# A state-space block and a mixture of experts on one core: hand-written engine orders made anew, softplus rounding moved to ACT, small norm work moved to DVE

## The chip, the core and the metric

The kernel runs on one core of a Trainium2 chip. A core has five engines that each work through their own instructions in order and meet only at semaphores: PE (TensorE, matmul), DVE (VectorE), ACT (ScalarE), POOL (GpSimd) and SP (SyncE), which here only issues DMA transfers. The metric is the device time of one execution in microseconds; less is better. All data are float32 in and out.

## The reference

The input x is one sequence of 2048 tokens of 128 features. Two residual blocks follow, each behind a layer norm whose scale and shift come from a small conditioning vector:

```python
mod = (_silu(L0_c) @ L0_wmod).reshape(...)         # sa, ca, ga, sb, cb, gb
h = _layernorm(x) * (1 + ca) + sa
x = x + ga * ssm(h)
h = _layernorm(x) * (1 + cb) + sb
x = x + gb * moe(h)
```

The first block is a state-space model: a causal convolution of four taps per feature and silu give xc; delta = softplus(xc Wd + bd), B = xc Wb, C = xc Wc with 16 states; then over time

```python
decay = jnp.exp(A[None] * dt[:, :, None])
h = decay * h + dt[:, :, None] * xt_[:, :, None] * bt[:, None, :]
y = jnp.einsum('bdn,bn->bd', h, ct)
```

and y times sigmoid(h Wg + bg) goes through Wo. The second block has 8 experts of width 256. All are computed for every token: silu(h w0) * (h w1), then wo, weighted by a softmax over the two largest of 8 gate logits (zero for the others). The sums over experts are taken in one accumulation.

## The kernel before

**Chunks.** The 2048 tokens are cut into five chunks, SZ = (256, 512, 512, 512, 256). The 128 x 16 states make 2048 rows, which are 16 groups of 128 partitions (8 features by 16 states). For each chunk and group, a broadcast DMA brings the delta and delta*xc rows of 8 features to 128 partitions.

**Pieces.** All work is cut into pieces named kind:chunk, and the dictionary ORDER (line 56) has a written-out list of pieces for each of SP, PE, ACT, DVE and POOL, and one, bank, that gives the order in which the three PSUM banks p_dve are taken. "lin:0*2" means the next two lin pieces of chunk 0. The function pieces() expands a list, and each engine's block runs over it and emits what the kind asks for, with its waits. In the text, "scan 2.12" is piece number 12 of kind scan in chunk 2. The kinds that matter:

- stat1, stat2: the norm's statistics, on DVE, then on POOL (lines 638 to 653) four small operations: eps added to the variance, the mean negated, power -0.5, mean times that. tok1 and tok2 on ACT apply them token by token, norm1 and norm2 transpose (PE) and evict (ACT).
- conv, gate, z, b, c: the convolution and the projections on PE, from 128x512 tiles; b has a PSUM bank of its own, p_b, and waits until all mix pieces of the chunk before are done. ACT evicts the others.
- z, exp, ln on ACT, sft and delta: softplus. sft on POOL (DVE for chunk 0) makes zu = (1 + e) - 1 in one instruction (line 657), zr + e, and their difference; delta on DVE joins it with ln(1 + e). dx on POOL multiplies by xc. dst and xst store both to DRAM, bc is one of the 16 broadcasts back, into one of six slots (ND = 6), tile pair.
- decay (ACT, exp of pair), mix (DVE, pair times p_b into a p_dve bank), scan (DVE, the recurrence, tile h; it frees the slot), hc (POOL, h times C), sum (PE, four hc per piece, into p_y).
- gated, attn: gate and output projection, x updated; then norm2, logits, eq, recip, top, route: the expert weights; wT their transposition (PE, ACT), wst their store, wb the broadcast of two experts' rows into wrow; h2w (POOL) the normed tokens times an expert's weight.
- up, lin, down: of 16 blocks of 128 hidden columns each, up is three PE passes over w0 (a high and a low part) and a silu on ACT; lin is w1 times h2w on PE and then, on DVE, times the silu; down is the matmul with wo into p_out. yT scales, transposes back, and adds to x; out stores.

```python
            def table(name):
                if loaded[0] != name:
                    act.preload_act_table_set(name)
                    loaded[0] = name
```

PE writes what ACT evicts to two banks p_act in turn, so a matmul for ACT waits until ACT has evicted the piece two turns before. The rings of silu_up and hid have four slots.

## Time and profile before

| | us |
|---|---|
| median of three runs | 314.31 |
| lowest, highest | 312.57, 315.57 |
| the profiled execution | 316.08 |
| its span, first to last instruction | 314.2 |
| mean granted TensorE clock in it | 0.911 |

The page of the profile gives one execution. Part 1 is each engine's busy time, the groups give instructions of one line and form with what they waited for, and the chain follows the last instruction back through what released each. Views by window cut the span where the reader chooses. PE stands for matmuls and PEld for weight loads beside them. A group's idle time is that of its engine just before its instructions, and costs something only where somebody waits for that engine.

### The profile page before, as it was taken

What the parts mean: (1) busy time and instruction counts of PE and PEld (TensorE: products, weight loads), DVE (VectorE), ACT (ScalarE), POOL (GpSimd) and SP (SyncE); (2) the same over time, 40 slices, a digit from 0 to 9 for tenths busy, and PEclk for the clock granted to TensorE, in tenths of its full rate; (3) what the DMA queues carried; (4) which work ended last, traced back from release to release, by engine and by line L of the source; (5) the groups of instructions that cost most, each with busy time, mean ns of one, the idle gap of its engine ahead of it and who ended that gap; (6) DMA issues with size and microseconds to landing.
All of it is one profiled execution on the core that took longest, in us unless ns stands there. A gap on an engine that the chain in (4) does not pass through costs nothing.

```text
span 314.2 us, 3937 instructions
## 1 busy us (share of the span) xinstructions
PE 250.5 (80%) x935; PEld 139.1 (44%) x935; DVE 204.8 (65%) x413; ACT 203.0 (65%) x317; POOL 184.3 (59%) x226
## 2 busy tenths in 40 slices
PE   2559448615668879959499999799999899999995
PEld 2323212201333667624145554345565345555993
DVE  2861787794795867958278999784259694433432
ACT  1657957567962769863688988668558767361331
POOL 2677887894797766469617755693514594332210
PEclk9999796957655979989969999999999999999998
DMA  7907579999699955799925667960004870002300
GB/s 244 386 18 195 174 229 233 240 241 293 155 219 249 252 150 135 208 230 228 242 82 134 155 165 204 269 215 35 0 1 142 233 246 20 0 1 72 98 2 17
DMA packets 17959, 50.37 MB, mean 160 GB/s; under 512 B 2152, under 2 KB 3320, under 8 KB 17552
## 3 DMA queue, kind: packets, MB, share of 16 engines
q1 hardware_dynamic: 17936, 50.11, 58.7%
q8 instruction: 8, 0.13, 0.2%
q14 instruction: 15, 0.12, 0.1%
HBM read 46.90 MB, written 3.21 MB: 159 GB/s over the span
## 4 chain that ended last, share of the span: by engine, by line
PE 40%; DMA 20%; issue 12%; ACT 11%; POOL 8%; DVE 5%; SPq 1%; DVEq 0%; POOLq 0%; ACTq 0%
DMA pair<-delta_rows 18%; PE p_dve L837 11%; PE p_out L847 10%; ACT L334 5%; POOL hc L673 4%; PE p_act L828 4%; PE p_act L830 3%; PE p_act L829 3%; DVE h L586 2%; ACT silu_up L456 2%; PE p_act L768 2%; PE p_y L796 2%; POOL zu L657 1%; DMA hid<-in_mod 1%; ACT pair L429 1%
## 5 line engine op out<-in xcount | busy, mean ns | idle before, releaser
L673 POOL TENSOR_TENSOR hc<-h,cb 128x512 f32<-128x512 f32 (+1 forms) x80 | 85.2, 1074 | 31.4 <-DVE h L586 28.1
L628 DVE TENSOR_TENSOR hid<-silu_up,p_dve 128x512 f32<-128x512 f32 (+1 forms) x80 | 45.9, 576 | 62.2 <-PE p_dve L837 38.0
L429 ACT ACTIVATE pair<-pair,neg_a 128x512 f32<-128x512 f32 (+1 forms) x80 | 49.5, 633 | 46.2 <-DMA pair<-delta_rows 46.0
L837 PE MATMUL p_dve<-h2w,w 128*128 128x512 f32 (+1 forms) x160 | 71.6, 537 | 7.7 <-POOL h2w L715 7.7
L586 DVE TENSOR_TENSOR_SCAN h<-pair,h,p_dve 128x512 f32<-128x512 f32 (+1 forms) x64 | 73.2, 1144 | 1.7 <-DVE p_dve L571 0.7
L847 PE MATMUL p_out<-hid,wo 128*128 128x512 f32 (+1 forms) x160 | 70.9, 526 | 0.3
L334 ACT ACT_TABLE_LOAD x53 | 68.0, 1283 | 1.6 <-PEq L893 0.7
L715 POOL TENSOR_TENSOR h2w<-h,wrow 128x512 f32<-128x512 f32 (+1 forms) x40 | 42.3, 1061 | 38.0 <-PE p_dve L837 20.2
L456 ACT ACTIVATE silu_up<-p_act 128x512 f32<-128x512 f32 (+1 forms) x80 | 39.7, 510 | 37.4 <-PE p_act L830 30.8
L571 DVE TENSOR_TENSOR p_dve<-pair,p_b 128x512 f32<-128x512 f32 (+1 forms) x80 | 46.3, 579 | 17.6 <-DMA pair<-delta_rows 11.3
L828 PE MATMUL p_act<-h_hi,w_hi 128*128 128x512 f32 (+1 forms) x80 | 48.2, 602 | 9.1 <-ACT silu_up L456 8.8
L837 PEld LDWEIGHTS p_dve<-h2w,w 128*128 128x128 f32 x160 | 29.8, 201 | 29.1 <-issue 19.0
L847 PEld LDWEIGHTS p_out<-hid,wo 128*128 128x128 f32 x160 | 29.3, 195 | 16.6 <-issue 10.3
L828 PEld LDWEIGHTS p_act<-h_hi,w_hi 128*128 128x128 f32 x80 | 15.9, 199 | 31.0 <-ACT silu_up L456 19.4
L830 PE MATMUL p_act<-h_hi,w_lo 128*128 128x512 f32 (+1 forms) x80 | 29.1, 364 | 0.0
L829 PE MATMUL p_act<-h_lo,w_hi 128*128 128x512 f32 (+1 forms) x80 | 28.9, 361 | 0.0
L796 PE MATMUL p_y<-hc,const 128*32 128x512 f32 (+1 forms) x160 | 21.4, 612 | 6.6 <-POOL hc L673 6.6
L829 PEld LDWEIGHTS p_act<-h_lo,w_hi 128*128 128x128 f32 x80 | 16.2, 203 | 7.7 <-issue 7.0
L768 PE MATMUL p_act<-hT,diag 128*128 128x512 f32 (+1 forms) x32 | 16.0, 650 | 4.2 <-ACT hT L368 4.2
L363 ACT ACTIVATE xn<-x,shift,rstd 128x128 f32<-128x128 f32 x32 | 13.3, 483 | 8.2 <-POOL shift L653 8.1
L830 PEld LDWEIGHTS p_act<-h_hi,w_lo 128*128 128x128 f32 x80 | 16.1, 202 | 2.2
L761 PE MATMUL p_act<-const,xn 128*128 128x128 f32 x32 | 7.0, 344 | 8.6 <-ACT gth L376 3.6
(98 smaller groups left out, 234.0 us busy)
## 6 DMA issues: line engine op xcount, KB each, us to landing
pair<-delta_rows SPq DMA_DIRECT2D x48, 512.0 KB, 6.2
pair<-delta_rows SPq DMA_DIRECT2D x32, 256.0 KB, 3.9
wrow<-gate_rows SPq DMA_DIRECT2D x12, 512.0 KB, 7.0
wrow<-gate_rows SPq DMA_DIRECT2D x8, 256.0 KB, 3.8
h<-in_w SPq DMA_DIRECT2D x1, 1024.0 KB, 6.1
w<-in_w SPq DMA_DIRECT2D x1, 1024.0 KB, 9.8
wo<-in_wo SPq DMA_DIRECT2D x1, 1024.0 KB, 11.7
x<-in_x SPq DMA_DIRECT2D x1, 896.0 KB, 7.8
```

Source lines behind the costliest of these rows:

```text
L334: act.preload_act_table_set(name)
L429: nc.scalar.activation(slot, slot, ACT.Exp, scale=neg_a[:, g:g + 1]).then_inc(s["decayed"], 1)
L456: nc.scalar.activation(silu_up[:, n % NSU, 0:w], bank_[:, 0:w], ACT.Silu).then_inc(s["act_free"], 1)
L571: dve.tensor_tensor(bank_of(piece)[:, 0:w], dx_of(n, w), p_b[:, 0:w], ALU.mult).then_inc(s["mixed"], 1)
L586: dve.tensor_tensor_scan(h[:, k, 0:w], decay_of(n, w), bank_[:, 0:w], first, ALU.mult, ALU.add).then_inc(s["scanned"], 1)
L628: dve.tensor_tensor(hid[:, n % NU, 0:w], silu_up[:, n % NSU, 0:w], bank_[:, 0:w], ALU.mult).then_inc(s["multiplied"], 1)
L673: pool.tensor_tensor(hc[:, n % NHC, 0:w], h[:, k, 0:w], cb[:, c % 2, 0:w], ALU.mult).then_inc(s["hc_ready"], 1)
L828: pe.matmul(bank_[:, 0:w], w0_hi[:, cols], hi, start=True, stop=False)
L829: pe.matmul(bank_[:, 0:w], w0_hi[:, cols], lo, start=False, stop=False)
L830: pe.matmul(bank_[:, 0:w], w0_lo[:, cols], hi, start=False, stop=True).then_inc(s["act_full"], 1)
L837: pe.matmul(bank_[:, 0:w], w1[:, k * P:(k + 1) * P], h2w[:, e % NHW, 0:w], start=True, stop=True).then_inc(s["dve_full"], 1)
L847: pe.matmul(p_out[:, 0:w], wo[:, k, :], hid[:, n % NU, 0:w], start=(k == 0), stop=(k == NH - 1)).then_inc(s["down_done"], 1)
```

## The change

It has three parts.

1. All six lists of ORDER are written anew. The pieces are the same but for ten more on DVE (shift1 and shift2 of five chunks). A line or two of the lists, before and after:

```diff
-        dst:0 xst:0 bc:0*11 dst:1 bc:0 xst:1 bc:0*4 bc:1*11 dst:2 bc:1 xst:2 bc:1*4 bc:2*2 wst:0 bc:2 wb:0 bc:2 wb:0
+        dst:0 xst:0 bc:0*13 dst:1 xst:1 bc:0*3 bc:1*13 wst:0 bc:1 wb:0 bc:1 wb:0 xst:2 dst:2 wb:0 bc:1 bc:2*2 wb:0
```

2. For chunks 1 to 4, (1 + e) - 1 is made by two ACT instructions behind exp, and sft on POOL no longer makes it (chunk 0 stays on DVE).
3. Of the norm's four POOL operations only the power stays. DVE adds eps at the end of the statistics, and a new DVE piece, shift1 or shift2, makes -mean * rstd in one operation.

```diff
@@ act, kind exp
                     nc.scalar.activation(ze[:, 0:w], za[:, 0:w], ACT.Exp, scale=-1.0).then_inc(s["ze_ready"], 1)
+                    if c > 0:
+                        act.wait_ge(s["ze_ready"], c + 1)
+                        nc.scalar.activation(zu[:, 0:w], ze[:, 0:w], ACT.Identity, bias=1.0).then_inc(s["one_up"], 1)
+                        act.wait_ge(s["one_up"], c)
+                        nc.scalar.activation(zu[:, 0:w], zu[:, 0:w], ACT.Identity, bias=-1.0).then_inc(s["zu_ready"], 1)
@@ dve, statistics
+                own = slice(TILES[c], TILES[c + 1])
+                dve.wait_ge(s["stat" + q], TILES[c + 1])
+                dve.tensor_scalar(veps[:, int(q) - 1, own], mv[:, own, 1], EPS, None, ALU.add).then_inc(s["veps" + q], 1)
@@ dve, pieces
+                if kind in ("shift1", "shift2"):
+                    q = kind[5]
+                    mv, rstd, shift = (mv1, rstd1, shift1) if q == "1" else (mv2, rstd2, shift2)
+                    own = slice(TILES[c], TILES[c + 1])
+                    dve.wait_ge(s[f"rstd{q}_ready"], c + 1)
+                    dve.scalar_tensor_tensor(shift[:, own], mv[:, own, 0], -1.0, rstd[:, own], ALU.mult,
+                                             ALU.mult).then_inc(s["shift" + q], 1)
@@ pool, kinds stat1 and stat2
-                    pool.wait_ge(s["stat" + q], TILES[c + 1])
-                    pool.tensor_scalar(ve, mv[:, own, 1], EPS, None, ALU.add).then_inc(s["veps" + q], 1)
-                    pool.tensor_scalar(shift[:, own], mv[:, own, 0], -1.0, None, ALU.mult).then_inc(s["veps" + q], 1)
                     pool.wait_ge(s["pool_set"], 1)
-                    pool.wait_ge(s["veps" + q], 2 * (c + 1))
-                    pool.tensor_tensor(rstd[:, own], ve, mhalf[:, 0:J], ALU.pow).then_inc(s[f"rstd{q}_ready"], 1)
-                    pool.wait_ge(s[f"rstd{q}_ready"], c + 1)
-                    pool.tensor_tensor(shift[:, own], shift[:, own], rstd[:, own], ALU.mult).then_inc(s["shift" + q], 1)
+                    pool.wait_ge(s["veps" + q], c + 1)
+                    pool.tensor_tensor(rstd[:, own], veps[:, int(q) - 1, own], mhalf[:, 0:J],
+                                       ALU.pow).then_inc(s[f"rstd{q}_ready"], 1)
@@ pool, kind sft
-                    pool.tensor_scalar(zu[:, 0:w], ze[:, 0:w], 1.0, 1.0, ALU.add, ALU.subtract).then_inc(s["zu_ready"], 1)
```

PE's loop also gets a kind "fill", which no list uses.

Three places of the orders follow. The names are those of the kernel; line numbers differ a little between the two.

On ACT, where chunk 2's decays end, before. The first two pair rows are decays 2.15 and 3.0, the next are 3.1 and 3.2 together, and 3.3; silu_up is up 1.3, then 1.4 and 1.5:

```order
L429 ACTIVATE pair<-pair,neg_a 128x512
L414 ACTIVATE zl<-ze 128x256
L429 ACTIVATE pair<-pair,neg_a 128x512
L334 ACT_TABLE_LOAD
L456 ACTIVATE silu_up<-p_act 128x512
L334 ACT_TABLE_LOAD
L429 ACTIVATE pair<-pair,neg_a 128x512 x2
L334 ACT_TABLE_LOAD
L456 ACTIVATE silu_up<-p_act 128x512 x2
L334 ACT_TABLE_LOAD
L429 ACTIVATE pair<-pair,neg_a 128x512
L334 ACT_TABLE_LOAD
```

After. The pair rows are decays 2.12 and 2.13, then 2.14, then 2.15, 3.0 and 3.1; the four silu_up are ups 1.6 to 1.9:

```order
L423 ACTIVATE pair<-pair,neg_a 128x512 x2
L416 COPY cb<-p_act 128x512
L423 ACTIVATE pair<-pair,neg_a 128x512
L323 ACT_TABLE_LOAD
L450 ACTIVATE silu_up<-p_act 128x512 x4
L323 ACT_TABLE_LOAD
L423 ACTIVATE pair<-pair,neg_a 128x512 x3
L323 ACT_TABLE_LOAD
L365 ACTIVATE gth<-p_act,cvec 128x512
```

Before, decays of chunk 3 stand between the silus of ups 1.3 to 1.6; after, ups 1.0 to 1.9 all stand ahead of decay 2.15. ACT has 53 table loads before and 45 after; between decay 2.0 and decay 3.0 there are 6 before and 10 after.

On PE, around b:2 (p_b is written by it; p_act by up, p_dve from h2w by lin, p_out by down, p_y by sum), before:

```order
L828 MATMUL p_act<-h_hi,w_hi 128x256
L829 MATMUL p_act<-h_lo,w_hi 128x256
L830 MATMUL p_act<-h_hi,w_lo 128x256
L796 MATMUL p_y<-hc,const 32x512 x4
L784 MATMUL p_b<-xc,wb_rep 128x512
L837 MATMUL p_dve<-h2w,w 128x256 x2
L847 MATMUL p_out<-hid,wo 128x256
```

After:

```order
L843 MATMUL p_dve<-h2w,w 128x256
L834 MATMUL p_act<-h_hi,w_hi 128x256
L835 MATMUL p_act<-h_lo,w_hi 128x256
L836 MATMUL p_act<-h_hi,w_lo 128x256
L853 MATMUL p_out<-hid,wo 128x256
L843 MATMUL p_dve<-h2w,w 128x256 x3
L853 MATMUL p_out<-hid,wo 128x256 x2
L843 MATMUL p_dve<-h2w,w 128x256
L853 MATMUL p_out<-hid,wo 128x256 x2
L790 MATMUL p_b<-xc,wb_rep 128x512
```

Before, six ups and no lin or down of chunk 0 stand ahead of b:2, and sum 1.2 is just ahead of it. After, ten ups, ten lins and nine downs do, of which four ups and all lins and downs stand behind sum 1.2.

On SP, the store of chunk 1's gate rows (gate_rows<-wT) among the broadcasts of chunk 2, before; the pair rows ahead of it are broadcasts 2.7 to 2.12 (one, then five):

```order
L311 DMA pair<-delta_rows 128x1x1024
L302 DMA delta_rows<-dx 128x512
L311 DMA pair<-delta_rows 128x1x1024 x5
L314 DMA gate_rows<-wT 8x512
L311 DMA pair<-delta_rows 128x1x1024
L322 DMA wrow<-gate_rows 128x1024
```

After; the eight ahead of it are 2.2 to 2.9:

```order
L311 DMA wrow<-gate_rows 128x512
L300 DMA pair<-delta_rows 128x1x1024 x8
L303 DMA gate_rows<-wT 8x512
L300 DMA pair<-delta_rows 128x1x1024
L311 DMA wrow<-gate_rows 128x1024 x2
```

Before, thirteen broadcasts of chunk 2 stand ahead of this store, after, ten. The new list also has dst:3 and xst:3 behind the last broadcast of chunk 2 and delta:4 behind gated:3 on DVE, where before all of them stood among the broadcasts and scans of chunk 2, and yT:3 directly ahead of yT:4.

## Rows read from the trace of the kernel before

**Rows 1.** Page, part 1: busy us (share of the span) x instructions
```profile
PE 250.5 (80%) x935; PEld 139.1 (44%) x935; DVE 204.8 (65%) x413; ACT 203.0 (65%) x317; POOL 184.3 (59%) x226
```

**Rows 2.** View of windows, cut at b:2, b:3 and b:4; last: PEclk, DMA share, GB/s
```profile
0.00:32.00 32.00, 17.22 (x43) 9.62 (x43) 15.58 (x63) 18.34 (x35) 17.73 (x33) 1.00 0.61 211
32.00:54.00 22.00, 12.47 (x45) 4.80 (x46) 17.44 (x32) 16.30 (x32) 19.11 (x22) 0.77 0.70 212
54.00:94.50 40.50, 21.90 (x80) 9.79 (x78) 31.81 (x48) 29.61 (x45) 31.16 (x33) 0.70 0.95 229
94.50:160.40 65.90, 54.05 (x212) 33.23 (x213) 46.10 (x82) 43.53 (x65) 43.53 (x48) 0.86 0.83 203
160.40:228.10 67.70, 64.73 (x231) 32.61 (x231) 50.00 (x88) 51.53 (x72) 40.95 (x43) 0.99 0.53 144
228.10:310.30 82.20, 79.73 (x328) 48.83 (x326) 43.49 (x102) 43.18 (x70) 31.79 (x49) 1.00 0.25 78
310.30:314.20 3.90, 0.41 (x2) 0.20 (x2) 0.42 (x1) 0.47 (x1) 0.00 (x0) 0.79 0.10 34
```

**Rows 3.** Timeline of DVE and ACT, end of chunk 2's scans: start us, us
```profile
142.95 1.27 DVE L586 TENSOR_TENSOR_SCAN h<-pair,h,p_dve 128x512 f32<-128x512 f32 x1
...
154.34 0.72 ACT L429 ACTIVATE pair<-pair,neg_a 128x512 f32<-128x512 f32 x1 [1.60 <-DMA pair<-delta_rows]
...
155.07 1.28 ACT L334 ACT_TABLE_LOAD   x1
...
156.37 1.09 ACT L456 ACTIVATE silu_up<-p_act 128x512 f32<-128x512 f32 x2
...
157.05 0.69 DVE L628 TENSOR_TENSOR hid<-silu_up,p_dve 128x512 f32<-128x512 f32 x1 [5.28 <-issue]
...
159.08 1.27 DVE L586 TENSOR_TENSOR_SCAN h<-pair,h,p_dve 128x512 f32<-128x512 f32 x1
```

**Rows 4.** Groups by line and form: busy us, mean ns | idle before
```profile
L334 ACT ACT_TABLE_LOAD x53 | 68.0, 1283 | 1.6 <-PEq L893 0.7
...
L657 POOL TENSOR_SCALAR zu<-ze 128x512 f32<-128x512 f32 x3 | 5.8, 1938 | 0.8 <-ACT ze L407 0.8
...
L407 ACT ACTIVATE ze<-zbuf 128x512 f32<-128x512 f32 x3 | 1.9, 619 | 0.0
...
L647 POOL TENSOR_SCALAR veps<-mv 128x4 f32<-128x4 f32 x6 | 1.4, 234 | 3.3 <-DVE mv L493 2.9
...
L618 DVE TENSOR_TENSOR gt<-const,topi 128x16 f32<-128x16 f32 x4 | 0.5, 170 | 0.1
```

**Rows 5.** Timeline of POOL and DVE: two products at one time
```profile
146.35 1.28 POOL L673 TENSOR_TENSOR hc<-h,cb 128x512 f32<-128x512 f32 x1
...
146.63 1.28 DVE L563 TENSOR_TENSOR delta<-zl,zbuf 128x256 f32<-128x256 f32 x1
```

**Rows 6.** Timeline of DVE, PE and POOL: scan 1.11, b:2, the first h2w
```profile
85.45 1.28 DVE L586 TENSOR_TENSOR_SCAN h<-pair,h,p_dve 128x512 f32<-128x512 f32 x1
...
94.50 2.04 PE L784 MATMUL p_b<-xc,wb_rep 128*128 128x512 f32 x2 [0.49 <-DVE p_dve L571]
...
96.59 0.73 POOL L715 TENSOR_TENSOR h2w<-h,wrow 128x256 f32<-128x256 f32 x1 [1.67 <-DMA wrow<-gate_rows]
```

**Rows 7.** Chain that ended last, 277 to 283 us: start us, us, what
```profile
278.32 0.23 PE p_act L829
...
278.79 0.86 PE p_dve L837 x2
```

**Rows 8.** Timeline of ACT, POOL and DVE: gates of chunk 1, its first h2w and lin
```profile
127.40 0.57 ACT L450 COPY wT<-p_act 8x512 f32<-8x512 f32 x1 [0.48 <-PE p_act L818]
...
137.43 1.26 POOL L715 TENSOR_TENSOR h2w<-h,wrow 128x512 f32<-128x512 f32 x1 [3.01 <-DMA wrow<-gate_rows]
...
140.92 0.69 DVE L628 TENSOR_TENSOR hid<-silu_up,p_dve 128x512 f32<-128x512 f32 x1 [2.93 <-PE p_dve L837]
```

More of the change, by code:

```diff
@@ L62 @@
+        bc:2*8 wst:1 bc:2 wb:1*2 bc:2*5 dst:3 xst:3 wb:1 bc:3*5 wb:1 bc:3*8 wst:2 bc:3 wb:2*2 bc:3*2 wb:2*2 dst:4
+        xst:4 bc:4*9 out:0 wst:3 bc:4*2 wb:3 out:1 bc:4*5 wb:3*3 wst:4 out:2 wb:4*4 out:3 out:4""",
     "pe": """
[L63 to L65 removed]
@@ L119 @@
[L119 to L125 removed]
+        norm1:0 z:0 b:0 proj:0 c:0 norm1:1 gate:0 conv:1 z:1 c:1 sum:0 gate:1 norm1:2 sum:0 conv:2 b:1 sum:0 z:2 sum:0
```

124 lines of the change are left out of this document (58 added, 66 removed).

## The prediction

> **What bounds the kernel now.** I read the page first [rows 1]: PE is busy 250.5 us of a span of 314.2, and the next engine, DVE, 204.8; none fills the span. So the question is when PE has work, and the view of windows answers it [rows 2]. I cut it where the matmul for B of a chunk (piece b) runs, because all mixing of that chunk waits for it. In the first 94.5 us PE is busy 51.6 us, little more than half of each stretch, at a granted clock of 0.77 and 0.70 in the second and third. From b:2 (94.5) to b:3 (160.4) it is busy 54.1 of 65.9. Behind b:3 it is busy 64.7 + 79.7 = 144.4 of 149.9 us at a clock of 0.99 and 1.00: there PE is the bound, and its order is nearly gapless. Between 54.0 and 94.5 the DMA share is 0.95: chunk 1 is bound by its broadcasts.
>
> So the end stands at: time of b:3, plus PE's work behind it, plus 3.9 us for the last eviction and store. Chunk 2's scans decide when b:3 can run, since it overwrites the bank that the mixes of chunk 2 read. The third view is the timeline of that place [rows 3]. Scan 2.12 ends at 144.2 and frees the slot for the pair of chunk 3's third group (3.2). This lands, and ACT does the decay 3.2 at 154.34. Only then does it load a table (1.28 us) and do silu of up 1.4 and 1.5, which stood behind that decay; DVE's lin 1.4 at 157.05 had sat 5.28 us for them, and behind it in DVE's order wait the last mix and scan 2.15 (159.08). A scan of chunk 2 thus waits for a broadcast of chunk 3. That is a loop through three orders, not a lack of any engine.
>
> **The change part by part.**
>
> *Table loads.* Each change of kind on ACT costs 1.283 us [rows 4]; there are 53 before and 45 after, so ACT loses 8 x 1.283 = 10.3 us. But between decay 2.0 and decay 3.0 I count 6 before and 10 after, 5.1 us more, and the saving lies behind b:3. ACT is not the bound there; I take 1 us of the end for it, out of the 149.9 - 144.4 = 5.5 us that PE is not busy. Bounds: 0 to 5.
>
> *Softplus rounding on ACT.* It removes POOL's 128x512 scalar operation of 1938 ns for three chunks and the half size for one: 3 x 1.94 + 1.0 = 6.8 us of POOL. It adds two Identity passes on ACT. None stands in the trace; the nearest row is exp on the same tile, 619 ns, so 3 x 2 x 0.62 + 2 x 0.41 = 4.5 us of ACT. The chain from exp to delta loses about 1.9 us on POOL and gains 1.2 us on ACT. For chunk 1, delta is on the way to the first broadcast, but it now stands behind seven scans of chunk 0, where it was behind five. I take 0; bounds -1.5 to +2.
>
> *Norms.* Three small POOL operations of each of ten norms go (0.23 us for the eps [rows 4], the other two alike: some 7 us in all), two DVE ones come. The nearest rows are DVE's 128x16 comparison of two SBUF operands, 0.17 us, so 20 x 0.17 = 3.4 us of DVE, and a trip DVE-POOL-DVE takes the place of four steps on POOL. On the path to tok2 this is between -0.5 and +0.5 us. I take 0. DVE has about 20 us idle in each stretch behind 94.5, which hides it; the shift does stand in DVE's order, so a late power on POOL would hold the scans behind it.
>
> There is a row that speaks against this piece. DVE's delta of 128x256 took 1.28 us at 146.63, ending 0.28 us after the POOL product that had begun at 146.35 [rows 5]; the lin of 128x512, twice the columns but with one operand in PSUM, takes 0.69 [rows 3]. The Trainium skill, page "SBUF — State Buffer", section "Who interferes with whom", says that a DVE instruction with two SBUF inputs and a GpSimd instruction that reads SBUF exclude each other for the whole of one instruction. The row agrees. The new shift has two SBUF inputs (mean and rstd). From rows: each shift may wait up to one 128x512 POOL product, 1.28 us; ten give 12.8 us of DVE at most, and for the three norms of chunks 1 to 3 on the feed-forward's way 3.8 us. That is rival (d).
>
> *Setup.* Conv:0 no longer has proj:0 inside it, and exp:0 stands ahead of c:0: about 1 us earlier for the first delta. Chunk 1 is paced by the DMA share of 0.95 and by its own delta, so I give this nothing at the end.
>
> *Chunk 0's feed-forward moves ahead of b:2.* Before, six up pieces and no lin or down stand ahead of b:2. After, 10 up, 10 lin and 9 down do, and the first h2w stands behind hc 1.11 on POOL. Scan 1.11 ends at 86.7 [rows 6]; hc takes 1.3, the first h2w 0.73 (as at 96.59), so lin starts at 88.8. At full clock a lin or down of 512 columns takes 0.86 us and each of up's three passes 0.23 [rows 7], half for chunk 0's 256 columns. Behind that point: 19 x 0.43 + 4 x 3 x 0.115 = 9.6 us, and at 1.2 GHz twice that, 19.1. So b:2 runs between 98.4 and 107.9, against 94.5. The clock of this stretch was 0.70, with PE half idle; now it has work in it. I take 99.5: 5 us late. Bounds +2 (chunk 1 loses part of the stall of its scans) to +13.
>
> *From b:2 to b:3.* DVE was busy 46.1 of 65.9 us. What leaves: lins of chunk 0 that now lie ahead, net 1.9 us of DVE work by counting pieces; the loop. ups 1.0 to 1.9 now stand ahead of decay 2.15, so the eight lins ahead of scan 2.15 need no pair of chunk 3. From the end of scan 2.12 (144.2) to the start of 2.15 (159.1) are 14.9 us, holding three mixes and four lins of about 0.68, two scans of 1.27 and a delta of 1.28, 8.6 us of DVE work: 6.3 go. Third, wT:1 stood behind decay 2.10 and its store behind 13 broadcasts; the copy was at 127.40 and the first h2w of chunk 1 at 137.43, after 3.01 us of POOL waiting for wrow [rows 8]. Now it stands behind decay 2.4 and ten broadcasts, and the 2.9 us that DVE waited for the first lin of chunk 1 go.  The stage: 65.9 - 1.9 - 6.3 - 2.9 = 54.8. Floor: about 47 us, 16 mixes and scans at 1.96 (31.4), 14 lins and the small work of chunk 1. So b:3 at 99.5 + 54.8 = 154.3 against 160.4: -6.1.
>
> *Behind b:3.* What PE has left there changes little. Of chunk 1 there are 4 up, 2 lin fewer and 1 down more (-4 x 0.69 - 2 x 0.86 + 0.86 = -3.6); but gate:3, a fourth sum of chunk 2, and norm1, conv and z of chunk 4 now lie behind: priced by columns 0.86 + 1.0 + 0.43 + 4 x 0.43 + 0.43 = +4.4. Net +0.8. delta:4 moves from among the scans of chunk 2 to behind gated:3. Its store and first broadcast then come after chunk 3's scans; but before, chunk 4 had to wait for b:4 (228.1) anyway, so I count 0 (up to +8 below). yT:3 and its store move from the start of chunk 4's feed-forward to just ahead of yT:4: 0 to 1, I take 0.5, beside the last store in the 3.9 us.
>
> **Sum**, against the profiled execution (316.08 us; span 314.2, 1.9 around it): -6.1 + 0.8 - 1.0 + 0.5 = -5.8, so 310.3. The median of the three runs, 314.31, lies 1.8 lower: 308.5.
>
> **The rivals.** A measurement of this kernel tells about 1% (3.1 us) from no change.
> (a) Slower: b:2 late. PE does the added pieces at 1.2 GHz, b:2 runs at 107.9, 13.4 late; chunk 2 shortens by 11.1; b:3 at 162.7, +2.3, then +0.8 + 0.5, and the 1 us of the loads does not come because runs of four equal pieces make PE wait for its three banks: some 1.5 us more. +5.1, so 319. It decides from b:2 past 106. For: the clock of 0.70. Against: the added work itself keeps PE busy.
> (b) Back to even: chunk 4 late. delta:4 behind gated:3 makes sum:4 arrive when PE has nothing else; PE idles 5 to 8 us behind b:3, 308.5 + 5.5 = 314. For: chunk 4's first broadcast now follows chunk 3's last scan by a store and a landing. Against: PE has all of chunk 2's and 3's feed-forward to do meanwhile.
> (c) More: chunk 2 reaches its floor of 47 us instead of 54.8, and b:2 comes at 97: b:3 at 144 to 147, 7 to 10 ahead of the forecast's 154.3: about 300. For: of the 19.8 us that DVE idles there I took out only 6.3 + 2.9, and the rest may go too. Against: four more table loads in that stage.
> (d) The port: each of three shifts costs the feed-forward chain 1.28 and DVE its wait: +3.8, so 312.3. It is the rule of the Trainium skill told above, by [rows 5].
> Chances: forecast 0.42, (a) 0.17, (b) 0.15, (c) 0.20, (d) 0.06. The range 298 to 318 reaches to (c) and most of the way to (a) and is to hold 8 in 10. Faster by over 1%: 0.37 of the forecast's 0.42, (c)'s 0.20 and 0.03 of the rest, 0.60; same 0.22, mostly (b) and (d); slower 0.18, (a) and a little of (b).
>
> **What would show it.** In the changed kernel's profile: 45 table loads; b:2 between 97 and 103 and clock above 0.75 between 54 and 94; no lin of chunk 1 ahead of scan 2.15 that waits for a silu behind a pair; b:3 near 154; PE busy over 95% from there; scan 4.0 not before PE has run out of chunk 3. Wrong if b:2 is past 106, if scans of chunk 2 still step by over 3.6 us, or if PE has gaps of several us behind b:3.

## The result, and the profile after

The changed kernel takes 286.48 us in the median of four runs (284.78 to 286.53), against 314.48 for the kernel before in four (312.57 to 315.57). The ratio is 0.9103, with a 95% interval of 0.9047 to 0.9158: 9% faster. The forecast was 308.5 us and its range ended at 298. The sign was right; the size and the range were wrong. The profiled execution took 286.44 us, its span 284.7, so 29.5 us less span than before, where the steps of the forecast came to 5.8.

Part 1 of the page of the changed kernel answers to [rows 1]:

```profile
PE 239.3 (84%) x935; PEld 134.4 (47%) x935; DVE 204.7 (72%) x433; ACT 194.9 (68%) x317; POOL 168.0 (59%) x192
```

PE is busy 11.2 us less with the same 935 matmuls, because more of them ran at the higher clock (the mean of a lin's matmul is 510 ns, before 537); the span lost 29.5. So most of the gain is idle time of PE. The view of windows, cut at about the same places of the work as [rows 2] (the first scan, a little ahead of scan 1.0, then b:2, b:3, b:4 and the last matmul), says where. Columns: stretch, its length, busy us (instructions) of PE, PEld, DVE, ACT, POOL, then granted clock, DMA share, GB/s:

```profile
0.00:27.00 27.00, 14.73 (x41) 8.66 (x41) 12.84 (x62) 15.27 (x29) 8.14 (x13) 0.94 0.73 245
27.00:49.50 22.50, 12.87 (x42) 4.62 (x42) 17.20 (x34) 18.60 (x33) 17.57 (x21) 0.62 0.82 226
49.50:90.40 40.90, 27.79 (x122) 16.27 (x122) 37.02 (x66) 32.16 (x53) 31.74 (x35) 0.75 0.96 225
90.40:136.50 46.10, 40.95 (x166) 22.70 (x165) 40.75 (x76) 38.91 (x59) 33.12 (x34) 1.00 0.89 225
136.50:197.20 60.70, 58.99 (x227) 29.90 (x226) 52.13 (x92) 45.85 (x69) 44.11 (x43) 1.00 0.77 192
197.20:280.90 83.70, 83.55 (x342) 52.05 (x340) 44.39 (x105) 43.71 (x77) 33.32 (x48) 1.00 0.30 85
```

| stage | before | after | difference | forecast |
|---|---|---|---|---|
| start to b:2 | 94.5 | 90.4 | -4.1 | +5.0 |
| b:2 to b:3 | 65.9 | 46.1 | -19.8 | -11.1 |
| b:3 to the last matmul | 149.9 | 144.4 | -5.5 | +0.3 with the 0.5 of the tail |
| behind it | 3.9 | 3.8 | -0.1 | 0 |

Two thirds of the gain lie between b:2 and b:3. The rows of before are one execution, and at 316.08 us it was slower than all four timed ones, so a few of the 29.5 us are scatter; kernels below with the old order show how much. DVE's row there says of what it is made: before it was busy 46.1 of 65.9 us and idle 19.8 [rows 2]; now it is busy 40.75 of 46.1 and idle 5.35. Idle time gave 14.4 us, work that left the stage 5.4.

The timeline of the same place as [rows 3], the end of chunk 2's scans, on ACT and DVE of the changed kernel:

```profile
122.38 0.72 ACT L423 ACTIVATE pair<-pair,neg_a 128x512 f32<-128x512 f32 x1 [2.29 <-DMA pair<-delta_rows]
...
130.03 1.28 ACT L323 ACT_TABLE_LOAD   x1
131.33 1.09 ACT L450 ACTIVATE silu_up<-p_act 128x512 f32<-128x512 f32 x2
134.23 1.30 ACT L450 ACTIVATE silu_up<-p_act 128x512 f32<-128x512 f32 x2 [1.81 <-PE p_act L836]
135.55 1.28 ACT L323 ACT_TABLE_LOAD   x1
...
132.68 0.69 DVE L632 TENSOR_TENSOR hid<-silu_up,p_dve 128x512 f32<-128x512 f32 x1 [1.23 <-PE p_dve L843]
...
135.08 1.27 DVE L590 TENSOR_TENSOR_SCAN h<-pair,h,p_dve 128x512 f32<-128x512 f32 x1
```

The silus at 131.33 and 134.23 no longer stand behind a decay whose pair is in flight. The lin at 132.68 waits 1.23 us, for PE, where the one at 157.05 sat 5.28 [rows 3], and scan 2.15 runs at 135.08. Over the whole kernel, ACT's wait for broadcasts fell to a quarter, and between b:2 and b:3 from 18.3 to 3.6 us. First the row of before from the view of waits (us in total, times, longest), then the group of after (idle before it at the end):

```profile
ACT pair L429 <- DMA pair<-delta_rows: 46.0, 34, 4.3
```

```profile
L423 ACT ACTIVATE pair<-pair,neg_a 128x512 f32<-128x512 f32 (+1 forms) x80 | 47.1, 628 | 10.6 <-DMA pair<-delta_rows 10.4
```

### The profile page after: what moved, and what is told of

It is laid out like the page before. It is cut to its first block, busy times and chain, and to the rows that moved or that the text cites. A ratio compares the mean times of both kernels' runs of the same rounds, so it can differ in the third digit from the quotient of the medians.

```text
span 284.7 us, 3924 instructions
## 1 busy us (share of the span) xinstructions
PE 239.3 (84%) x935; PEld 134.4 (47%) x935; DVE 204.7 (72%) x433; ACT 194.9 (68%) x317; POOL 168.0 (59%) x192
## 4 chain that ended last, share of the span: by engine, by line
PE 49%; POOL 3%; ACT 3%; DVE 3%; issue 3%; DVEq 0%; POOLq 0%; ACTq 0%
PE p_out L853 16%; PE p_dve L843 15%; PE p_act L834 4%; PE p_act L836 4%; PE p_act L835 4%; PE p_y L802 3%; POOL hc L671 1%; ACT L323 1%; DVE h L590 1%; PE p_dve L810 1%; PE p_dve L817 1%; ACT pair L423 1%; PE p_act L793 1%; PE p_dve L859 1%; ACT xn L352 1%
## 5 line engine op out<-in xcount | busy, mean ns | idle before, releaser
L671 POOL TENSOR_TENSOR hc<-h,cb 128x512 f32<-128x512 f32 (+1 forms) x80 | 82.8, 1059 | 25.1 <-DVE h L590 21.0
L590 DVE TENSOR_TENSOR_SCAN h<-pair,h,p_dve 128x512 f32<-128x512 f32 (+1 forms) x64 | 71.3, 1136 | 6.1 <-issue 4.9
L450 ACT ACTIVATE silu_up<-p_act 128x512 f32<-128x512 f32 (+1 forms) x80 | 39.7, 511 | 44.7 <-PE p_act L836 39.6
L843 PE MATMUL p_dve<-h2w,w 128*128 128x512 f32 (+1 forms) x160 | 63.1, 510 | 2.0 <-POOL h2w L713 1.2
L853 PE MATMUL p_out<-hid,wo 128*128 128x512 f32 (+1 forms) x160 | 63.4, 512 | 0.0
L323 ACT ACT_TABLE_LOAD x45 | 57.7, 1283 | 1.5 <-PEq L899 0.7
L423 ACT ACTIVATE pair<-pair,neg_a 128x512 f32<-128x512 f32 (+1 forms) x80 | 47.1, 628 | 10.6 <-DMA pair<-delta_rows 10.4
L575 DVE TENSOR_TENSOR p_dve<-pair,p_b 128x512 f32<-128x512 f32 (+1 forms) x80 | 44.1, 576 | 7.6 <-DMA pair<-delta_rows 3.6
L834 PE MATMUL p_act<-h_hi,w_hi 128*128 128x512 f32 (+1 forms) x80 | 40.7, 509 | 1.9 <-ACT silu_up L450 1.6
L843 PEld LDWEIGHTS p_dve<-h2w,w 128*128 128x128 f32 x160 | 28.9, 189 | 22.2 <-issue 15.1
L802 PE MATMUL p_y<-hc,const 128*32 128x512 f32 (+1 forms) x160 | 20.5, 589 | 9.9 <-POOL hc L671 9.8
L651 POOL TENSOR_TENSOR rstd<-veps,mhalf 128x4 f32<-128x4 f32 (+1 forms) x10 | 9.0, 899 | 21.3 <-DVE veps L490 21.3
```

What stands on the lines that cost most here:

```text
L423: nc.scalar.activation(slot, slot, ACT.Exp, scale=neg_a[:, g:g + 1]).then_inc(s["decayed"], 1)
L450: nc.scalar.activation(silu_up[:, n % NSU, 0:w], bank_[:, 0:w], ACT.Silu).then_inc(s["act_free"], 1)
L575: dve.tensor_tensor(bank_of(piece)[:, 0:w], dx_of(n, w), p_b[:, 0:w], ALU.mult).then_inc(s["mixed"], 1)
L590: dve.tensor_tensor_scan(h[:, k, 0:w], decay_of(n, w), bank_[:, 0:w], first, ALU.mult, ALU.add).then_inc(s["scanned"], 1)
L671: pool.tensor_tensor(hc[:, n % NHC, 0:w], h[:, k, 0:w], cb[:, c % 2, 0:w], ALU.mult).then_inc(s["hc_ready"], 1)
L834: pe.matmul(bank_[:, 0:w], w0_hi[:, cols], hi, start=True, stop=False)
```

## The experiments

My theory was: the gain is the orders', above all that ACT no longer waits for a pair of chunk 3 ahead of the silus which chunk 2's lins need. The rivals: the gates of chunk 1 alone; the start, where POOL's products had held DVE; the code; and a gain that lies behind b:3. The first two experiments split orders from code, the others take these one by one.

Each ratio is to the kernel before on the same chip, with its 95% interval. The kernel before took between 310.5 and 314.5 us, depending on the chip, and yT3_early (below) has the changed kernel's own time within 0.2% but a ratio 1.6% higher. So kernels of different chips are not told apart by their ratios to better than that. Line numbers shift by a few between kernels.

**Which part: orders or code.** code_only has the changed code under the orders of before, with the ten shift pieces put in; orders_only has the new orders and the code of before.

```diff
code_only, DVE
-        rep:0 diag:0 stat1:0 mods:0 fold:0 conv:0*3 proj:0 conv:0 stat1:1 stat1:2 stat1:3 sft:0 stat1:4 delta:0
+        rep:0 diag:0 stat1:0 mods:0 shift1:0 fold:0 conv:0*3 proj:0 conv:0 stat1:1 stat1:2 shift1:1 stat1:3 sft:0
+        stat1:4 delta:0 shift1:2 shift1:3 shift1:4 mix:0*3 scan:0 mix:0 scan:0 mix:0 scan:0 mix:0 scan:0 mix:0 scan:0
```

> The changed kernel's code (rounding on ACT, eps and shift on DVE) under the orders of before; the new shift pieces stand behind the next statistics, for chunks 1 to 4 of norm 1 behind delta:0. Theory A (the orders bring the gain): within 1% of before, 312 to 317 us. Theory B (relief of POOL and shorter norm and softplus chains bring a good part): 300 to 308 us.

> The new orders with the code of before (POOL makes the rounding and all four norm operations; no shift pieces). Theory A: 285 to 291 us, at most 4 us over the changed kernel. Theory B: 293 to 302 us, since POOL is 13.5 us busier in an order measured without that work.

code_only: 316.10 us, 1.0101 (1.0051 to 1.0151). orders_only: 287.61 us, 0.9240 (0.9154 to 0.9326). The orders make the gain; under the old orders the code alone costs 1%. Its first scan started at 33.8 us, 2.4 later than before, and its convolution 1.4 later, waiting for the first transposed tile. The place that I gave shift1:0 has a part in this: it stands behind mods:0, and ran at 9.22 us. In the changed kernel it stands ahead of mods:0 and ran at 7.12, and the first tok1 was earlier than before (7.32 us, before 7.78). So the 1% is no measure of the code by itself. Timelines of DVE, code_only and after:

```profile
9.22 0.15 DVE L519 SCALAR_TENSOR_TENSOR shift<-mv,rstd 128x2 f32<-128x2 f32 x1
```

```profile
7.12 0.16 DVE L508 SCALAR_TENSOR_TENSOR shift<-mv,rstd 128x2 f32<-128x2 f32 x1 [0.91 <-POOL rstd L651]
```

Two more take the halves of the code under the new orders. norms_only has the rounding back on POOL, rounding_only has the norm's steps back on POOL and no shifts.

```diff
norms_only, ACT and POOL
-                    if c > 0:
-                        nc.scalar.activation(zu[:, 0:w], ze[:, 0:w], ACT.Identity, bias=1.0).then_inc(s["one_up"], 1)
-                        nc.scalar.activation(zu[:, 0:w], zu[:, 0:w], ACT.Identity, bias=-1.0).then_inc(s["zu_ready"], 1)
...
+                    pool.tensor_scalar(zu[:, 0:w], ze[:, 0:w], 1.0, 1.0, ALU.add, ALU.subtract).then_inc(s["zu_ready"], 1)
rounding_only, DVE
-        diag:0 stat1:0 shift1:0 rep:0 mods:0 fold:0 conv:0*4 stat1:1 shift1:1 sft:0 delta:0 proj:0 stat1:2 stat1:3
+        diag:0 stat1:0 rep:0 mods:0 fold:0 conv:0*4 stat1:1 sft:0 delta:0 proj:0 stat1:2 stat1:3 mix:0 scan:0 mix:0
```

> New orders, eps and shift of the norms on DVE as in the changed kernel, rounding of 1 + exp on POOL as before (POOL 6.8 us busier, ACT 4.5 us less). If the code's part of the gain, about 1.4% by orders_only, comes from the norms: 285 to 288 us. If it comes from the rounding: 288 to 291 us.

> New orders, rounding of 1 + exp on ACT as in the changed kernel, all four norm operations on POOL as before, no shift pieces. The counterpart of norms_only: 288 to 291 us if the norms carry the code's part, 285 to 288 us if the rounding does.

norms_only: 288.34 us, 0.9263 (0.9194 to 0.9332). rounding_only: 284.32 us, 0.9141 (0.9074 to 0.9208), faster than either range expected. These two ran on one chip, four executions each, and the slowest of the one (285.57) is under the fastest of the other (287.13): rounding on ACT with the norms on POOL is 1.4% faster than the opposite. On another chip best and yT3_early (below) differ in the norms alone, and the one with all norm steps on POOL is 0.4% faster, within the intervals. So moving the norm's steps brings nothing that can be told and may cost a little, and the rounding is what the code adds, about 1%. That figure is worked out from the two pairs; no pair on one chip has the rounding alone. The group of delta on DVE shows what the rounding takes away. First orders_only, then the changed kernel; the idle time before the group stands last:

```profile
L551 DVE TENSOR_TENSOR delta<-zl,zbuf 128x512 f32<-128x512 f32 (+1 forms) x5 | 3.3, 666 | 4.4 <-POOL zbuf L649 4.3
```

```profile
L567 DVE TENSOR_TENSOR delta<-zl,zbuf 128x512 f32<-128x512 f32 (+1 forms) x5 | 3.2, 648 | 1.3 <-ACT zl L408 0.6 <-POOL zbuf L659 0.5
```

**The loop, from both sides.** My theory was that the loop (scan 2.12, pair 3.2, decay 3.2, silu, lin, scan 2.15) is the largest single cost between b:2 and b:3. no_loop is the kernel before with only ups 1.3 to 1.5 taken ahead of decays 3.0 to 3.3 in ACT's list:

```diff
-        up:0*2 wT:1 up:0 decay:2*2 up:0 up:1*2 yT:0 up:1 decay:2 z:4 decay:2 exp:4 decay:2 ln:4 decay:3 up:1 decay:3*2
-        up:1*2 decay:3 up:1 decay:3*2 up:1 decay:3 up:1 gate:4 tok2:2 up:1*2 decay:3 norm2:2 decay:3*2 up:1*3 top:2
+        up:0*2 wT:1 up:0 decay:2*2 up:0 up:1*2 yT:0 up:1 decay:2 z:4 decay:2 exp:4 decay:2 ln:4 up:1*3 decay:3*4 up:1
+        decay:3*2 up:1 decay:3 up:1 gate:4 tok2:2 up:1*2 decay:3 norm2:2 decay:3*2 up:1*3 top:2 decay:3*2 up:1*2 wT:2
```

> The kernel before with one edit on ACT: ups 1.3, 1.4, 1.5 stand ahead of decays 3.0 to 3.3 instead of between them, so that the last scans of chunk 2 no longer wait for pairs of chunk 3. Theory L (the loop costs what I took out, 6.3 us): b:3 at 153 to 155 us and a time of 306 to 310 us. Theory M (the loop is one of many of its kind and its time is spent at the next wait): b:3 at 157 to 160, time 311 to 315 us.

309.64 us, 0.9895 (0.9849 to 0.9942); the time fits Theory L, and b:3, at 147.2, came earlier than either theory had it. Its windows from b:2 to b:3 and behind:

```profile
91.60:147.20 55.60, 48.62 (x211) 30.48 (x212) 45.12 (x82) 38.06 (x60) 41.40 (x47) 0.94 0.87 224
147.20:298.60 151.40, 143.53 (x550) 80.32 (x548) 93.66 (x190) 96.67 (x144) 74.71 (x94) 0.99 0.40 113
```

b:3 comes 13.0 us earlier than in [rows 2], 10.3 of it inside the stage. But the 65.9 us of [rows 2] are the longest that the old order of this stage took without a seam (below). In weights_late, code_only, new_to_27 and logits_late, which all keep the loop, the stage took 62.7, 65.2, 64.0 and 59.3 us. So taking the loop out is worth between 4 and 10 us of the stage, and the 10.3 is its upper end. The 2.9 us by which b:2 came earlier are scatter: nothing ahead of it was changed.

Of the 13.0 the span keeps only 9.4 (304.8 against 314.2), and this profiled execution, 306.77 us, was the fastest of ten; by medians 2.6 us are left. From b:3 to the end the old order takes 157.6 us here and 153.8 before. In logits_late, with b:3 at 154.9, it took 152.6. So a b:3 that is 5 us early was kept, and one that is 13 us early in part only.

loop_in_new puts the loop back into the changed kernel: three decays of chunk 3 stand ahead of the four silus.

```diff
-        wT:1 decay:2*4 ln:3 decay:2 up:1*4 yT:0 decay:2*2 tok1:4 up:1*2 decay:2*2 c:3 decay:2 up:1*4 decay:2 decay:3*2
-        gate:3 up:1 decay:3*3 up:1*4 decay:3 tok2:2 decay:3 norm2:2 up:1 top:2 decay:3*5 wT:2 up:2*2 yT:1 up:2*2
+        wT:1 decay:2*4 ln:3 decay:2 up:1*4 yT:0 decay:2*2 tok1:4 up:1*2 decay:2*2 c:3 decay:2*2 decay:3*3 up:1*4
+        gate:3 up:1 decay:3*2 up:1*4 decay:3 tok2:2 decay:3 norm2:2 up:1 top:2 decay:3*5 wT:2 up:2*2 yT:1 up:2*2
```

> The changed kernel with one edit on ACT: ups 1.6 to 1.9 stand behind decays 2.15, 3.0, 3.1 and 3.2 instead of ahead of 2.15. DVE's lins 1.6 and 1.7, which stand ahead of scan 2.15, then wait for a pair of chunk 3. It has two table loads fewer (43). Theory L (what counts is that no feed-forward piece stands behind a decay whose pair is still under way): b:3 5 to 12 us later, time 290 to 298 us. Theory T (table loads are what counts): 283 to 287 us.

299.32 us, 0.9601 (0.9520 to 0.9681). Its timeline of ACT, then DVE, at the place:

```profile
137.48 0.72 ACT L423 ACTIVATE pair<-pair,neg_a 128x512 f32<-128x512 f32 x1 [6.33 <-DMA pair<-delta_rows]
139.76 0.72 ACT L423 ACTIVATE pair<-pair,neg_a 128x512 f32<-128x512 f32 x1 [1.56 <-DMA pair<-delta_rows]
142.03 0.72 ACT L423 ACTIVATE pair<-pair,neg_a 128x512 f32<-128x512 f32 x1 [1.56 <-DMA pair<-delta_rows]
142.77 1.28 ACT L323 ACT_TABLE_LOAD   x1
144.07 1.08 ACT L450 ACTIVATE silu_up<-p_act 128x512 f32<-128x512 f32 x2
...
144.75 0.69 DVE L632 TENSOR_TENSOR hid<-silu_up,p_dve 128x512 f32<-128x512 f32 x1 [10.85 <-issue]
...
150.40 1.27 DVE L590 TENSOR_TENSOR_SCAN h<-pair,h,p_dve 128x512 f32<-128x512 f32 x1
```

This is what a loop looks like: ACT sits on pair after pair, 6.33 us for the first of chunk 3, and DVE, whose lin needs the silu behind them, sits 10.85 and scans nothing that would free a slot. The row names "issue" and not ACT, since what releases the lin is put down to nothing that the profile shows; one has to ask what stands ahead of the silu. The windows from b:2 to b:3 and behind:

```profile
90.30:149.60 59.30, 42.79 (x167) 24.01 (x166) 41.08 (x76) 41.08 (x62) 36.31 (x36) 0.91 0.82 200
149.60:291.60 142.00, 140.26 (x556) 80.28 (x555) 95.34 (x195) 85.10 (x139) 74.30 (x88) 1.00 0.45 121
```

b:2 is where it was (90.3), b:3 is 13.1 us later, and the end 13.0 us later (297.7 against 284.7). The stage is 59.3 us instead of 46.1; seven other kernels with the new order of this stage took 45.5 to 46.9, so these 13.2 us are far outside the scatter. It had 43 table loads, two fewer than the changed kernel, and lost all the same.

**The gates of chunk 1.** gates_late has wT:1 behind decay 2.9 (before 2.10, after 2.4) and its store behind thirteen broadcasts, as before.

```diff
SP
-        bc:2*8 wst:1 bc:2 wb:1*2 bc:2*5 dst:3 xst:3 wb:1 bc:3*5 wb:1 bc:3*8 wst:2 bc:3 wb:2*2 bc:3*2 wb:2*2 dst:4
+        bc:2*11 wst:1 bc:2 wb:1*2 bc:2*2 dst:3 xst:3 wb:1 bc:3*5 wb:1 bc:3*8 wst:2 bc:3 wb:2*2 bc:3*2 wb:2*2 dst:4
ACT
-        wT:1 decay:2*4 ln:3 decay:2 up:1*4 yT:0 decay:2*2 tok1:4 up:1*2 decay:2*2 c:3 decay:2 up:1*4 decay:2 decay:3*2
+        decay:2*4 ln:3 decay:2 wT:1 up:1*4 yT:0 decay:2*2 tok1:4 up:1*2 decay:2*2 c:3 decay:2 up:1*4 decay:2 decay:3*2
```

> The changed kernel with the gates of chunk 1 late again: wT:1 on ACT behind decay 2.9 instead of 2.4, and its store on SP behind 13 broadcasts of chunk 2 instead of 10, as before. If the earlier gates carry part of the stage from b:2 to b:3: h2w:1.0 at 124 to 128 instead of 117.8, b:3 4 to 8 us later, time 290 to 295 us. If there was slack: b:3 within 2 us of 136.5, time 286 to 288 us.

293.98 us, 0.9482 (0.9427 to 0.9537). Timeline of POOL (first h2w of chunk 1) and DVE (first lin), and the window of the stage:

```profile
125.37 3.71 POOL L713 TENSOR_TENSOR h2w<-h,wrow 128x512 f32<-128x512 f32 x3 [7.67 <-DMA wrow<-gate_rows]
...
128.87 0.69 DVE L632 TENSOR_TENSOR hid<-silu_up,p_dve 128x512 f32<-128x512 f32 x1 [9.09 <-PE p_dve L843]
```

```profile
92.10:145.70 53.60, 42.93 (x166) 23.51 (x165) 40.85 (x76) 39.09 (x59) 34.08 (x35) 0.94 0.83 207
```

The same row of the changed kernel:

```profile
117.81 2.49 POOL L713 TENSOR_TENSOR h2w<-h,wrow 128x512 f32<-128x512 f32 x2 [1.72 <-DMA wrow<-gate_rows]
```

The first h2w comes 7.6 us later, the stage is 53.6 us instead of 46.1, so 7.5 longer, and the span 9.1 (293.8). This profiled execution was the slowest of five; by medians the loss is 7.5 us against the changed kernel, 7.1 against yT3_early on the same chip. Early gates are a term of their own beside the loop.

**How far the new order must reach.** Four kernels with the changed code follow the new orders up to a time and the old ones behind it: 27 and 50 us, b:2 and b:3. Beside the cut no list is rearranged. The cut at 27, SP's list, against the list of before:

```diff
-        dst:0 xst:0 bc:0*11 dst:1 bc:0 xst:1 bc:0*4 bc:1*11 dst:2 bc:1 xst:2 bc:1*4 bc:2*2 wst:0 bc:2 wb:0 bc:2 wb:0
...
+        dst:0 xst:0 bc:0*13 dst:1 xst:1 bc:0*3 bc:1*13 wst:0 bc:1 wb:0 bc:1 wb:0 xst:2 dst:2 wb:0 bc:1 bc:2*2 wb:0
```

The line with + is how the new list begins; a cut takes as much of it as the time allows.

> The changed kernel's code; each engine follows the new order up to the point at which the changed kernel's trace stands at 27 us (just ahead of the first mix), then the order of before for what is left. If the gain of the start (first scan 27.1 against 31.4) is kept to the end: 309 to 311 us. If chunk 1's DMA pace or later waits swallow it: 313 to 316 us.

> As new_to_27, with the new order up to 50 us of the changed kernel's trace (end of chunk 0's scans). Chunk 1 then starts at 50.8 instead of 54.5. Theory A by stages: 309 to 312 us, as the start's gain alone; chunk 0's own order brings nothing more.

> As new_to_27, with the new order up to b:2 (about 90 us). b:2 at 90 to 91 as in the changed kernel. If the feed-forward of chunk 0 done ahead of b:2 is what opens chunk 2: 298 to 303 us. If chunk 2's own order is what counts: 307 to 311 us.

> As new_to_27, with the new order up to b:3 and gate:3 (about 138 us). If the gain is made by b:3 (160.4 to 136.5, 24 us) and PE is the bound from there under either order: 287 to 292 us. If the order behind b:3 brings its own part: 293 to 300 us.

| new orders up to | us | ratio (95%) | b:2 | b:3 |
|---|---|---|---|---|
| 27 us | 313.88 | 1.0024 (0.9962 to 1.0087) | 93.4 | 157.4 |
| 50 us | 310.56 | 0.9888 (0.9828 to 0.9948) | 89.9 | 151.1 |
| b:2 | 315.15 | 1.0061 (1.0002 to 1.0120) | 90.4 | 158.4 |
| b:3 | 308.05 | 0.9858 (0.9738 to 0.9977) | 90.1 | 135.7 |

Chunk 0's own order thus brings 1.4% (new_to_50 against new_to_27, on one chip), where I had expected nothing. Its b:2 says more. new_to_50 has the old order of chunk 1, without any lin or down of chunk 0 ahead of b:2, and b:2 stands where the changed kernel has it, although this profiled execution (311.78 us) was slower than the median. So the new orders up to 50 us make b:2's gain of 4.1 us, and what the new orders do in chunk 1 adds nothing to it. new_to_b2, at 315.15, is slower than either range expected. Timeline of PE in new_to_50:

```profile
89.86 1.10 PE L801 MATMUL p_b<-xc,wb_rep 128*128 128x512 f32 x2 [0.40 <-DVE p_dve L586]
```

The later hybrids are worse than they should be: a seam makes waits of its own. In new_to_b2 scan 2.0 starts at 104.3, because delta:3 stands first in what is left of DVE's old list. In new_to_b3 delta:4 stands there, for which nothing was ready. new_to_b3_seam moves what feeds chunk 4 along with it:

```diff
DVE
-        yT:0 delta:3 mix:2 lin:1 scan:2 mix:2*2 lin:1 scan:2*2 lin:1 mix:2 lin:1 mix:2 scan:2 lin:1 scan:2 delta:4
...
-        mix:3 scan:3 logits:2 eq:2 lin:1*2 mix:3 scan:3 lin:1 recip:2 mix:3 scan:3 mix:3 lin:1 scan:3 mix:3 lin:1
...
+        scan:3 logits:2 eq:2 lin:1*2 mix:3 scan:3 delta:4 lin:1 recip:2 mix:3 scan:3 mix:3 lin:1 scan:3 mix:3 lin:1
```

> new_to_b3 with the seam mended. In new_to_b3 delta:4 stood first in what was left of DVE's order, and DVE waited 14.6 us there for chunk 4's softplus, which is no property of either order. Here delta:4 stands behind scan 3.6, sft:4 and dx:4 behind hc 3.3 and 3.6, dst:4 and xst:4 behind bc 3.11. If PE is the bound behind b:3 under either order: 286 to 292 us. If the order of before costs more than its seam behind b:3: 296 to 304 us.

304.09 us, 0.9779 (0.9708 to 0.9849). The view of waits, for each the wait that the seam makes; first new_to_b3, then new_to_b3_seam:

```profile
DVE delta L573 <- POOL zbuf L665: 14.6, 1, 14.6
```

```profile
DVE yg L603 <- PE p_y L808: 14.4, 2, 11.8
```

One wait of 14.6 us went and one of 11.8 came, so these two runs show that b:3 at 136 is had by the new orders up to there, but not what the old order behind b:3 costs by itself. From b:3 to the end they take 170.4 and 166.0 us, the changed kernel 148.2. That split stays open.

**The start.** Before, POOL splits the weights of the first feed-forward while DVE convolves chunk 0. The new order has this behind. weights_late does only that, in the kernel before:

```diff
POOL
-        stat1:0 weights:0*4 stat1:1 bias:0 bias:1 dx:0 stat1:2 stat1:3 stat1:4 bias:2 hc:0 sft:1 hc:0*2 dx:1 hc:0
+        stat1:0 stat1:1 bias:0 bias:1 dx:0 stat1:2 stat1:3 stat1:4 weights:0*4 bias:2 hc:0 sft:1 hc:0*2 dx:1 hc:0
```

> The kernel before with one edit: POOL's four weights products (1.4 us each) stand behind stat1:4 instead of ahead of stat1:1. Theory P (two-operand DVE work and POOL products exclude each other): the conv taps fall from 0.95 to about 0.56 us each, delta:0 from 1.25 to 0.42, and the first scan starts at 27.5 to 29.5 us instead of 31.4. Theory Q (the start is set by the order of c:0, gate:0 and proj:0): taps stay at 0.95, first scan at 31 us. The whole changes by 0 to -4 us in P, not at all in Q.

313.26 us, 1.0030 (0.9987 to 1.0072): no gain. Its taps and delta fell as Theory P says; its first scan started 1.3 us earlier, at 30.1, less than Theory P had, and b:2 was back at 95.2. Timelines of DVE in the start, of before (with the POOL row beside it), of weights_late and of after; x2 and x3 are taps of the convolution, delta is chunk 0's:

```profile
10.81 1.90 DVE L545 SCALAR_TENSOR_TENSOR zbuf<-hT,small,zbuf 128x256 f32<-128x256 f32 x2
...
20.82 1.25 DVE L563 TENSOR_TENSOR delta<-zl,zbuf 128x256 f32<-128x256 f32 x1
...
10.88 5.57 POOL L720 TENSOR_TENSOR w_lo<-h,w_hi 128x512 fp32r<-128x512 f32 x4 [3.14 <-ACT w_hi L466]
```

```profile
10.71 1.08 DVE L545 SCALAR_TENSOR_TENSOR zbuf<-hT,small,zbuf 128x256 f32<-128x256 f32 x2
...
18.73 0.39 DVE L563 TENSOR_TENSOR delta<-zl,zbuf 128x256 f32<-128x256 f32 x1
```

```profile
10.58 1.67 DVE L549 SCALAR_TENSOR_TENSOR zbuf<-hT,small,zbuf 128x256 f32<-128x256 f32 x3
...
16.54 0.42 DVE L567 TENSOR_TENSOR delta<-zl,zbuf 128x256 f32<-128x256 f32 x1
```

A tap took 0.95 us with POOL at work beside it, and 0.54 to 0.56 without, in both kernels that have POOL free there; delta took 1.25 and 0.39 to 0.42.

**What holds chunk 1.** DVE sat 5.84 us before the gate logits of chunk 0 among the scans of chunk 1; the row is of before:

```profile
80.24 0.25 DVE L607 MAX8 top<-p_dve 128x8 f32<-128x8 f32 x2 [5.84 <-PE p_dve L811]
```

logits_late puts logits:0 and eq:0 three mixes and scans later in DVE's and the banks' lists of before.

```diff
-        mix:1 scan:1 mix:1 scan:1 logits:0 mix:1 eq:0 scan:1 recip:0 mix:1 scan:1 mix:1 scan:1 mix:1 scan:1 mix:1
+        mix:1 scan:1 mix:1 scan:1 mix:1 scan:1 mix:1 scan:1 mix:1 scan:1 logits:0 eq:0 mix:1 recip:0 scan:1 mix:1
```

> The kernel before with logits:0 and eq:0 on DVE behind three more mixes and scans of chunk 1 (the bank list accordingly). DVE no longer sits 5.84 us in the middle of chunk 1. If that wait held b:2: scan 1.11 ends 4 to 6 us earlier than 86.7, b:2 at 90 to 92, time 309 to 312 us. If chunk 1 is bound by its broadcasts all the same: scan 1.11 earlier but b:2 at 93 to 95, time 311 to 315 us.

309.30 us, 0.9992 (0.9939 to 1.0044). Scan 1.11 ended at 83.0 instead of 86.7, and b:2 ran at 95.6, no earlier than the 94.5 of before. The last four scans of chunk 1 gave the time back, with a DMA share of 1.00:

```profile
54.00:95.60 41.60, 23.64 (x81) 10.89 (x81) 33.00 (x50) 31.00 (x47) 31.59 (x33) 0.66 1.00 241
```

So chunk 1 is not held by this wait. The changed kernel's row for chunk 1 has nearly the same length and share, 40.90 us at 0.96.

**The tail, and a version that takes the best parts.** yT3_early has yT:3 and its eviction after twelve lins of chunk 4, not sixteen. best is that with the code of rounding_only.

```diff
DVE
-        lin:3*3 mix:4*5 lin:3*3 attn:4 lin:3*3 logits:4 lin:3*3 yT:2 lin:3*4 lin:4*16 yT:3 yT:4""",
+        lin:3*3 mix:4*5 lin:3*3 attn:4 lin:3*3 logits:4 lin:3*3 yT:2 lin:3*4 lin:4*12 yT:3 lin:4*4 yT:4""",
```

> The changed kernel with yT:3 twelve instead of sixteen lins into chunk 4, so that chunk 3's store is off the end. I took 0.5 us for it: 285.5 to 286.5 us. If the store of chunk 3 hides wholly: no difference.

> New orders, rounding on ACT, all norm operations on POOL (rounding_only) and yT:3 early (yT3_early). If the two add up: 283 to 284.5 us, under the changed kernel. If rounding_only's 284.3 against 286.5 was the chip and not the kernel: 285 to 287 us.

yT3_early: 286.92 us, 0.9247 (0.9199 to 0.9295), to a kernel before that took 310.48 on that chip; by its own time it equals the changed kernel's 286.48. best: 285.66 us, 0.9205 (0.9142 to 0.9268). So the store of chunk 3 hides wholly, and the two do not add up. None of best and rounding_only (284.32 us, on another chip) is told apart from the changed kernel.

## Why the prediction was wrong

The mechanism was the right one in the main: the end is b:3 plus PE's work behind it, and b:3 was held by a loop of three orders and by late gates. Three terms were mis-sized, all in the same direction. Of the 23.7 us between the forecast's -5.8 and the measured -29.5 of span, b:2 has 9.1, the stage behind it 8.7 and the time behind b:3 5.8. (The "10.3 us" that "ACT loses" by table loads has an error of its own: between decay 2.0 and decay 3.0 the old list has 8 loads, not 6, so the new one adds 2.6 us there and not 5.1. No term of the sum hung on it.)

**"So b:2 runs between 98.4 and 107.9 ... I take 99.5: 5 us late."** It ran at 90.4. The step that failed is the one before it, "Scan 1.11 ends at 86.7": this time was read from the trace of before, behind a stretch whose order and start the change had altered. In the new trace scan 1.11 ends at 76.5, its hc at 79.0, and the first h2w starts there. From there b:2 is 11.4 us away, and in my forecast it was 99.5 - 88.0 = 11.5. So the stretch had the length that I gave it, and its start was 9.0 us wrong. That the lengths agree so well is partly luck, because PE's added work is not what filled it. Timeline of after, DVE, POOL and PE (of DVE scan 1.11 and the last mix of chunk 1, of PE downs of chunk 0 and b:2):

```profile
75.18 1.28 DVE L590 TENSOR_TENSOR_SCAN h<-pair,h,p_dve 128x512 f32<-128x512 f32 x1
...
78.96 1.42 POOL L713 TENSOR_TENSOR h2w<-h,wrow 128x256 f32<-128x256 f32 x2
...
88.80 0.69 DVE L575 TENSOR_TENSOR p_dve<-pair,p_b 128x512 f32<-128x512 f32 x1
...
89.56 1.03 PE L853 MATMUL p_out<-hid,wo 128*128 128x256 f32 x4
90.42 1.02 PE L790 MATMUL p_b<-xc,wb_rep 128*128 128x512 f32 x2
```

The last mix of chunk 1, for which b:2 waits, ends at 89.5, so PE's own queue holds b:2 by 0.9 us at most. That does not make the added work free, since nine of the ten lins stand ahead of this mix on DVE too, and a group of three of them waited for PE. From the end of scan 1.11 to b:2 are 13.9 us here and 7.8 before.

On the whole chunk 1 came out even. From its first scan (50.8, before 54.5) to b:2 are 39.6 us, before 40.0, and 35.8 to 39.6 in the other kernels with the old order there. So the step of the forecast that failed is "I give this nothing at the end" for the setup and the start, together with the old trace's 86.7: b:2 comes 4.1 us earlier because chunk 1 starts 3.7 us earlier, as new_to_50 shows (b:2 at 89.9). Why scan 1.11 itself is 10.2 us early is only partly shown: 3.7 are the start, logits_late shows 3.7 for DVE's wait, and the 2.8 left are within the scatter (no_loop, unchanged up to there, has it end at 83.8). The clock of the stretch changed as well: it was 1.00 between 78.0 and b:2, where before it was 0.50 between 88.0 and b:2.

**"6.3 go" for the loop.** It was worth 4 to 10 us in the stage taken from the old order, and 13.2 put into the new one. I had priced only what DVE idled between the end of scan 2.12 and the start of scan 2.15. I take it that each turn of a loop delays the slots that the next pairs need, so that later broadcasts and decays are late too; loop_in_new's waits of 6.33, 1.56 and 1.56 us in a row fit that, and no run takes it apart. ACT's 46.0 us of waiting for pairs, 18.3 of them between b:2 and b:3, were a row that pointed to it, and I had not read it. (It gives no price: gates_late has only 6.3 us of such waits, fewer than the changed kernel's 10.4, and is slower.)

**"The 2.9 us that DVE waited for the first lin of chunk 1 go."** gates_late gives 7.5. The wait that I took was that of one instruction; with the gates late, in the new order, the first lin waits 9.09. Loop and gates are not to be added: 13.2 + 7.5 would be more than the 14.4 us of idle time that went.

**Work in the stage.** "net 1.9 us ... by counting pieces" was 5.4 us of DVE. Of lins of chunk 0 there are 7 in the stage where there were 16; I counted those moved ahead of b:2 against those of chunk 1 taken in, and left out that one scan slid out over the cut and that delta:4 at 1.28 was replaced by a delta of 0.68. The stage now takes 46.1 us, a little under the floor of "about 47" that I had worked out for rival (c). So the floor was the right number, and the forecast should have gone nearer to it: I subtracted the two waits that I could name from 19.8 us of idle time and left 10.6 standing without a reason for them to stay.

**Behind b:3.** Forecast +0.3, measured -5.5. These are the rows of before and after for the whole of it:

```profile
160.40:310.30 149.90, 144.46 (x557) 81.43 (x556) 93.49 (x190) 94.71 (x142) 72.74 (x92) 0.99 0.38 108
```

```profile
136.50:280.90 144.40, 142.54 (x566) 81.95 (x564) 96.52 (x197) 89.56 (x146) 77.43 (x91) 1.00 0.50 130
```

PE's idle time fell from 5.4 to 1.9 us, where I took 1 of it, and its work by 1.9, with nine more matmuls in it. "PE's order is nearly gapless" held for the old order with b:3 where it was: in no_loop, with b:3 13.0 us earlier, the same order took 3.8 us more from b:3 to the end. "Net +0.8" of work was the wrong sign, -1.9. The new order passes a shift of b:3 on whole, 13.1 to 13.0 us in loop_in_new.

**The smaller terms.** Table loads: 45 at 1283 ns. "I take 1 us of the end": loop_in_new had fewer and was slower, so their number decides little. Rounding: the two passes took 629 and 630 ns per 512 columns, where I took the 619 of exp; 4.6 us of ACT in all against 4.5, and POOL lost exactly 6.8 (174.8 in norms_only, 168.0 after). But "I take 0" at the end was low: about 1% lies there, and in orders_only delta stood waiting for POOL 4.3 us in all, now 0.5. The norms took 6.5 us of POOL, as forecast, but 7.9 of DVE and not 3.4. (DVE's idle time behind 228.1 was 38.7 us, not "about 20"; nothing hung on it.) The tail: 0, where I took 0.5. The setup: "about 1 us earlier" was 4.3 us at the first delta (16.5, before 20.8), and "nothing at the end" for it alone is right by weights_late and new_to_27, but not together with chunk 0's order (new_to_50).

Groups of after, by form, for shifts and rounding:

```profile
L508 DVE SCALAR_TENSOR_TENSOR shift<-mv,rstd 128x4 f32<-128x4 f32 x6 | 3.3, 551 | 1.6 <-POOL rstd L651 1.6
...
L401 ACT ACTIVATE zu<-zu 128x512 f32<-128x512 f32 x3 | 1.9, 630 | 0.1
L399 ACT ACTIVATE zu<-ze 128x512 f32<-128x512 f32 x3 | 1.9, 629 | 0.1
```

**The rivals.** (a), b:2 late at 1.2 GHz, did not occur: PE ran at 2.4 GHz (granted clock 1.00) from 78.0 us to b:2, busy 11.7 of 12.4 us. (b), PE idle for chunk 4, did not either: PE is busy 83.55 of the last 83.7 us. (c), "more", was nearest, and at 300 still 13 us too slow: its stage of 47 us was right within 1 us, half of the rest is its b:2 at 97, which rested on the same 86.7, and the other half lies behind b:3. Its "four more table loads" are two. (d), the port, happened and cost nothing that can be told at the end (0.4% between best and yT3_early, within the intervals): the shifts of 128x4 took 551 ns in the mean, and up to 1.23 us, where the small comparison took 170 [rows 4], and DVE is busy 204.7 us against 196.8 in rounding_only, 7.9 us more for twenty small instructions. The rule of the Trainium skill, page "SBUF — State Buffer", section "Who interferes with whom", held, then, and worked for the change as well, at the start, where the taps lost 0.4 us each once POOL's products were moved away. I had searched it for harm only.

## What to carry to other kernels

When engines work through their lists in order, look for an instruction that stands behind one waiting for a transfer, where the transfer itself needs a buffer that the waiting chain must free; putting the ready work ahead of that one wait is worth more than the idle time directly before it. If much idle time in a stage has no reason of its own, set the range of the forecast down to the floor of the stage's work. And take no start time from an old trace behind a place whose order the change has altered: carry the duration, and work the start out anew. A re-order of this kind can't be judged by its parts: single edits taken from it moved the old kernel by 1% or nothing, the new orders up to b:3 by 1.4 and 2.2%, and two edits taken out of it again cost 4.5% (the loop) and 2.6% (the gates) of the time.

## What the runs showed of the hardware that I had not expected

A small DVE instruction can be held by a POOL product as long as a large one. Of 128x4 or 128x2 elements, the ten shifts took 136 ns at the least, 276 in the median and 1230 at the most, and the same addition of eps, with one SBUF operand, 168, 170 and 1187 ns. The four over 1 us, three shifts and one of the eps, each began 0.06 to 0.15 us behind the start of a POOL product and ended within 0.05 us of its end; one of them, in the timeline of DVE and POOL of after (POOL's row holds two products, 1.25 us each):

```profile
153.94 1.22 DVE L508 SCALAR_TENSOR_TENSOR shift<-mv,rstd 128x4 f32<-128x4 f32 x1
...
153.88 2.50 POOL L671 TENSOR_TENSOR hc<-h,cb 128x512 f32<-128x512 f32 x2
```

TensorE's granted clock followed the work that the order gave it. Between b:2 and b:3 it was 0.86 before and 1.00 after, with PE busy 82% and 89% of the stage; and b:2 itself, the same two matmuls, took 2.04 us before and 1.02 us right behind lins and downs of chunk 0. The wait just ahead of it does not decide this: in code_only PE waited for the last mix too, 0.85 us against 0.49, and b:2 took 1.10. There PE had worked without a gap from 88.0 to 91.0 us, and the granted clock went from 0.50 to 0.97 behind that; in the kernel before PE had stood idle for 1.97 us ahead of sum 1.2, and the clock was 0.50 up to b:2.
